# A graph network's last normalised tile: sums and squares by halves, output columns shared 416 to 608

### What is the reference?

```python
x = layernorm(x + L0_gnn_ref(...))                     # relational graph layer
x = layernorm(x + L1_gnn_ref(x, ...))                  # the end of the kernel:

# end of L1_gnn_ref(x, ...)
delta = relu(h @ Wd1 + bd1) @ Wd2 + bd2
L1 = layernorm(x + delta) * out_g + out_b              # rows of D = 1024, eps 1e-5
# and around it
result = layernorm(x + L1)                             # mean and variance of each row
```

### Which lines change?

For the last tile only: the first sum is taken over each bank by itself, the first when its four matmuls are done; the second product and sum are taken by halves; each half's squares are taken about the first half's mean, and the variance is put together from both halves, a correction for the mean, and eps; ScalarE writes and stores columns 0 to 415 and VectorE writes 416 to 1023; ScalarE stores rows 0 to 111 of its columns, and SyncE stores rows 112 to 124 over the whole width.

```diff
+CUT = 416
 ...
         @block.sync
             sp.wait_ge(f_done, T)
-            for rows in row_parts:
-                sp.dma_start(out_t[T - 1][rows, 512:D], ot[rows, (T - 1) % 2, 512:D]).then_inc(out_done[(T - 1) % 2], 16)
+            rows, rest = row_parts
+            sp.dma_start(out_t[T - 1][rows, CUT:D], ot[rows, (T - 1) % 2, CUT:D]).then_inc(out_done[(T - 1) % 2], 16)
+            sp.wait_ge(half_done, 1)
+            sp.dma_start(out_t[T - 1][rest], ot[rest, (T - 1) % 2]).then_inc(out_done[(T - 1) % 2], 16)
 ...
         # ScalarE
-            f_deviation(T - 1)
-
             t, u = T - 1, (T - 1) % 2
+            act.wait_ge(half_mean, 1)
+            act.activation(junk[:, 0:512], s5[:, u, 0:512], ACT.Square, bias=tl[:, 3:4], accum_out=tl[:, 4:5]).then_inc(half_sq, 1)
+            act.wait_ge(f_mv, T)
+            act.activation(junk[:, 512:D], s5[:, u, 512:D], ACT.Square, bias=tl[:, 3:4], accum_out=tl[:, 5:6]).then_inc(f_sq, 1)
+            act.wait_ge(f_sq, T)
+            act.wait_ge(half_bias, 2)
+            act.activation(sd5[:, u, 2:3], tl[:, 5:6], ACT.Sqrt, bias=tl[:, 6:7], scale=1.0 / D).then_inc(f_sd, 1)
+
             act.wait_ge(f_shift, t + 1)
             act.wait_ge(out_done[u], 32 * (t // 2))
-            act.activation(ot[:, u, 0:512], s5[:, u, 0:512], ACT.Identity, scale=rs5[:, u, 1:2],
+            act.activation(ot[:, u, 0:CUT], s5[:, u, 0:CUT], ACT.Identity, scale=rs5[:, u, 1:2],
                            bias=rs5[:, u, 2:3]).then_inc(half_done, 1)
             act.wait_ge(half_done, 1)
-            for rows in row_parts:
-                act.dma_start(out_t[t][rows, 0:512], ot[rows, u, 0:512]).then_inc(out_half, 16)
+            rows = row_parts[0]
+            act.dma_start(out_t[t][rows, 0:CUT], ot[rows, u, 0:CUT]).then_inc(out_half, 16)
 ...
         # TensorE, decode_2
                 if q == 1:
                     ins.then_inc(d2_mm, 1)
+                elif 2 * c + u == T - 1:
+                    ins.then_inc(half_mm, 1)
 ...
         # VectorE
+            def half_sum(t, q, total):
+                u = t % 2
+                part = slice(q * 512, (q + 1) * 512)
+                return dve.scalar_tensor_tensor(s5[:, u, part], pb[0:P, 2 + 2 * u + q], 1.0, x1(t)[:, part], ALU.mult, ALU.add,
+                                                accum_out=total)
+
+            def half_product(t, q, total):
+                u = t % 2
+                part = slice(q * 512, (q + 1) * 512)
+                return dve.scalar_tensor_tensor(s5[:, u, part], w5[:, u, part], rs5[:, u, 0:1], x_bo[:, u, part], ALU.mult,
+                                                ALU.add, accum_out=total)
+
             dve.wait_ge(fin_in, 48)
-            for t in range(T):
+            for t in range(T - 1):
                 decoded(t)
                 if t > 0:
                     last_shift(t - 1)
                 weighed(t)
-            last_shift(T - 1)
-            u = (T - 1) % 2
+            t, u = T - 1, (T - 1) % 2
+            dve.wait_ge(half_mm, 1)
+            dve.wait_ge(xb_done, T)
+            dve.wait_ge(f_done, t - 1)
+            half_sum(t, 0, mv5[:, u, 0:1])
+            last_shift(t - 1)
+            dve.wait_ge(d2_mm, 1 + T)
+            half_sum(t, 1, tl[:, 0:1]).then_inc(o_sum, 1)
+            dve.wait_ge(o_sum, T)
+            dve.tensor_scalar(mv5[:, u, 1:2], mv5[:, u, 0:1], tl[:, 0:1], -1.0 / D, ALU.add, ALU.mult).then_inc(o_mv, 1)
+            dve.wait_ge(o_mv, T)
+            dve.scalar_tensor_tensor(w5[:, u], s5[:, u], mv5[:, u, 1:2], go_b[:], ALU.add, ALU.mult).then_inc(o_gain, 1)
+            dve.wait_ge(o_sd, T)
+            dve.reciprocal(rs5[:, u, 0:1], sd5[:, u, 0:1]).then_inc(o_rstd, 1)
 ...
+            half_product(t, 0, tl[:, 1:2]).then_inc(half_res, 1)
+            dve.wait_ge(half_res, 1)
+            dve.tensor_scalar(tl[:, 3:4], tl[:, 1:2], -1.0 / 512, None, ALU.mult).then_inc(half_mean, 1)
+            half_product(t, 1, tl[:, 2:3]).then_inc(o_res, 1)
+            dve.wait_ge(o_res, T)
+            dve.tensor_scalar(mv5[:, u, 3:4], tl[:, 1:2], tl[:, 2:3], -1.0 / D, ALU.add, ALU.mult).then_inc(f_mv, 1)
 ...
+            dve.tensor_tensor(tl[:, 7:8], mv5[:, u, 3:4], tl[:, 3:4], ALU.subtract).then_inc(half_res, 1)
+            dve.wait_ge(half_res, 2)
+            dve.scalar_tensor_tensor(tl[:, 6:7], tl[:, 7:8], tl[:, 7:8], epsc[:, 0:1], ALU.mult, ALU.subtract).then_inc(half_bias, 1)
+            dve.wait_ge(half_bias, 1)
+            dve.wait_ge(half_sq, 1)
+            dve.scalar_tensor_tensor(tl[:, 6:7], tl[:, 4:5], 1.0 / D, tl[:, 6:7], ALU.mult, ALU.subtract).then_inc(half_bias, 1)
+            last_shift(t)
             dve.wait_ge(f_shift, T)
-            dve.wait_ge(out_done[u], 32 * ((T - 1) // 2))
-            dve.tensor_scalar(ot[:, u, 512:D], s5[:, u, 512:D], rs5[:, u, 1:2], rs5[:, u, 2:3], ALU.mult,
+            dve.wait_ge(out_done[u], 32 * (t // 2))
+            dve.tensor_scalar(ot[:, u, CUT:D], s5[:, u, CUT:D], rs5[:, u, 1:2], rs5[:, u, 2:3], ALU.mult,
                               ALU.add).then_inc(f_done, 1)
```

More of the change, by code:

```diff
@@ L142, in graph_kernel @@
         assert end5 <= adj1
-        (h, wa_s, h_hi, h_lo, zt, st4, small4, mv4, mv5, sd5, rs5), end4 = stack(y_base, [
+        (h, wa_s, h_hi, h_lo, zt, st4, small4, mv4, mv5, sd5, rs5, tl), end4 = stack(y_base, [
             ("h", [P, T, HB], F32), ("wa_s", [128, K2, HB], F32), ("h_hi", [P, T, HB], F32R),
@@ L146, in graph_kernel @@
             ("st4", [P, 2, 6], F32), ("small4", [P, 8], F32), ("mv4", [P, 2, 2], F32),
-            ("mv5", [P, 2, 4], F32), ("sd5", [P, 2, 4], F32), ("rs5", [P, 2, 4], F32)])
+            ("mv5", [P, 2, 4], F32), ("sd5", [P, 2, 4], F32), ("rs5", [P, 2, 4], F32), ("tl", [P, 8], F32)])
         assert end4 <= root_base, (end4, root_base)
@@ L229, in graph_kernel @@
         half_done, out_half = sem("half_done"), sem("out_half")
+        half_mm, half_res, half_mean, half_sq, half_bias = (sem(n) for n in ("half_mm", "half_res", "half_mean", "half_sq",
+                                                                            "half_bias"))
         out_done = [sem(f"out_done{u}") for u in range(2)]
@@ L348, in _ @@
             sp.wait_ge(f_done, T)
-            for rows in row_parts:
-                sp.dma_start(out_t[T - 1][rows, 512:D], ot[rows, (T - 1) % 2, 512:D]).then_inc(out_done[(T - 1) % 2], 16)
+            rows, rest = row_parts
+            sp.dma_start(out_t[T - 1][rows, CUT:D], ot[rows, (T - 1) % 2, CUT:D]).then_inc(out_done[(T - 1) % 2], 16)
+            sp.wait_ge(half_done, 1)
+            sp.dma_start(out_t[T - 1][rest], ot[rest, (T - 1) % 2]).then_inc(out_done[(T - 1) % 2], 16)
             for u in range(2):
                 sp.wait_ge(out_done[u], 32 * T // 2)
-            sp.wait_ge(out_half, 32)
+            sp.wait_ge(out_half, 16)
         @block.gpsimd
@@ L1478, in _ @@
                 weighed(t)
-            last_shift(T - 1)
-            u = (T - 1) % 2
+            t, u = T - 1, (T - 1) % 2
[12 more added lines that the diff above has]
+            dve.reciprocal(rs5[:, u, 0:1], sd5[:, u, 0:1]).then_inc(o_rstd, 1)
+            dve.wait_ge(o_rstd, T)
+            dve.wait_ge(xo_done, T)
+            dve.wait_ge(o_gain, T)
+            half_product(t, 0, tl[:, 1:2]).then_inc(half_res, 1)
[4 more added lines that the diff above has]
+            dve.tensor_scalar(mv5[:, u, 3:4], tl[:, 1:2], tl[:, 2:3], -1.0 / D, ALU.add, ALU.mult).then_inc(f_mv, 1)
+            dve.wait_ge(f_mv, T)
+            dve.wait_ge(half_mean, 1)
+            dve.tensor_tensor(tl[:, 7:8], mv5[:, u, 3:4], tl[:, 3:4], ALU.subtract).then_inc(half_res, 1)
[5 more added lines that the diff above has]
+            last_shift(t)
             dve.wait_ge(f_shift, T)
-            dve.wait_ge(out_done[u], 32 * ((T - 1) // 2))
-            dve.tensor_scalar(ot[:, u, 512:D], s5[:, u, 512:D], rs5[:, u, 1:2], rs5[:, u, 2:3], ALU.mult,
+            dve.wait_ge(out_done[u], 32 * (t // 2))
+            dve.tensor_scalar(ot[:, u, CUT:D], s5[:, u, CUT:D], rs5[:, u, 1:2], rs5[:, u, 2:3], ALU.mult,
                               ALU.add).then_inc(f_done, 1)
```

### Where does the old version spend its time?

The page is one execution under the profiler, slowest core; times in us unless marked ns, Lnnn a source line. Parts: engine busy times, 40 slices in busy tenths (PEclk is TensorE's granted clock), DMA queues, the critical chain, the costliest instruction groups (busy, mean ns, idle before and its releaser), DMA issues.

```text
span 592.0 us, 8385 instructions
## 1 busy us (share of the span) xinstructions
PE 571.5 (97%) x2584; PEld 394.8 (67%) x2584; DVE 391.1 (66%) x1002; ACT 213.9 (36%) x456; POOL 100.8 (17%) x90
## 2 busy tenths in 40 slices
PE   7899999999999999999999999999999999999992
PEld 3555555555567767675888888877877867455540
DVE  8888988888967788888513330018748667755554
ACT  7622233322212555553412221012223133366554
POOL 8300000000000000003075413401202230132230
PEclk9999999999999999999999999999999999999997
DMA  8500111111022212127410000600100100021123
GB/s 249 160 18 20 35 35 35 35 35 35 0 53 62 47 36 70 35 72 202 150 44 0 1 0 1 215 8 1 37 0 0 36 1 0 2 69 60 45 69 104
DMA packets 20848, 30.73 MB, mean 52 GB/s; under 512 B 5393, under 2 KB 15107, under 8 KB 20816
## 3 DMA queue, kind: packets, MB, share of 16 engines
q1 hardware_dynamic: 20662, 30.07, 17.2%
q10 hardware_dynamic: 154, 0.26, 0.1%
HBM read 25.20 MB, written 5.12 MB: 51 GB/s over the span
## 4 chain that ended last, share of the span: by engine, by line
PE 86%; DVE 4%; DMA 2%; issue 2%; DVEq 2%; SPq 1%; ACT 1%; POOL 0%
PE banks L729 14%; PE banks L929 12%; PE banks L1015 12%; PE banks L846 12%; PE banks L816 5%; PE banks L715 5%; PE banks L951 4%; PE banks L941 4%; PE banks L875 4%; PE banks L877 4%; PE banks L856 3%; PE banks L1005 3%; PE banks L820 2%; DVEq L1169 1%; DMA w_all<-in_L_gnn_W_rel 1%
## 5 line engine op out<-in xcount | busy, mean ns | idle before, releaser
L729 PE MATMUL banks<-w_all,xnT 128*125 128x429 f32 x320 | 129.1, 526 | 1.3 <-DMA w_all<-in_L_gnn_W_rel 1.3
L729 PEld LDWEIGHTS banks<-w_all,xnT 128*125 128x125 f32 x320 | 53.8, 188 | 31.8 <-issue 30.8
L846 PE MATMUL banks<-hT,w_s 128*128 128x250 f32 x320 | 68.7, 375 | 0.1
L846 PEld LDWEIGHTS banks<-hT,w_s 128*128 128x128 f32 x320 | 60.2, 189 | 8.9 <-issue 1.9
L875 PE MATMUL banks<-y_hi,adj 125*125 125x288 f32 x200 | 55.2, 304 | 0.6 <-DVE small L1240 0.6
L715 PEld LDWEIGHTS banks<-oh_code,oh_low 125*128 125x128 bf16 x320 | 30.4, 97 | 36.8 <-issue 29.3
L877 PE MATMUL banks<-y_lo,adj 125*125 125x286 f32 x200 | 53.5, 294 | 0.0
L377 POOL TENSOR_SCALAR xh<-x_first,small 125x1024 f32<-125x1024 f32 x6 | 7.4, 1243 | 250.9 <-DVE adj L1268 250.8
L1159 DVE TENSOR_TENSOR oh_code<-iota_c,edge 125x880 bf16<-125x880 f16 x82 | 50.0, 610 | 0.0
L1324 DVE TENSOR_SCALAR hT<-banks,g_c,b_c 128x125 f32<-128x125 f32 x60 | 19.4, 399 | 45.0 <-PE banks L831 45.0
L929 PE MATMUL banks<-adj,h_hi 125*128 125x250 f32 (+1 forms) x180 | 48.1, 366 | 0.0
(11 more groups left out here) (192 smaller groups left out, 914.5 us busy)
## 6 DMA issues: line engine op xcount, KB each, us to landing
xt<-in_x SPq DMA_DIRECT2D x15, 448.0 KB
out_x<-ot SPq DMA_DIRECT2D x9, 448.0 KB
w_s<-in_L_gnn_W SPq DMA_DIRECT2D x5, 512.0 KB, 6.3
w_all<-in_L_gnn_W_rel SPq DMA_DIRECT2D x8, 286.0 KB, 7.4
xn<-in_x SPq DMA_DIRECT2D x5, 448.0 KB
wd_s<-in_L_gnn_Wd SPq DMA_DIRECT2D x1, 2048.0 KB, 14.3
w_all<-in_L_gnn_W_root SPq DMA_DIRECT2D x4, 286.0 KB, 6.2
wo_s<-in_L_gnn_wo_weight SPq DMA_DIRECT2D x1, 1024.0 KB, 6.5
```

Source lines behind the costliest of these rows:

```text
L729: ins = pe.matmul(pb[0:P, 2 + 2 * v + n, 0:FH], xnT[:, u], w_all[:, u, n * FH:(n + 1) * FH], start=(u == 0), stop=(u == KD - 1))
L846: ins = pe.matmul(pb[:, 4 + f % 2, 0:2 * P], w1_s[:, k, f * 128:(f + 1) * 128], hT[:, k], start=(k == 0), stop=(k == KD - 1))
```

### How fast was the old version?

| what | value |
|---|---|
| time, median of 3 runs | 594.02 us |
| the profiled execution's own time | 594.06 us |
| its span in the trace | 592.0 us |
| busy share of the span: TensorE, VectorE, ScalarE | 97%, 66%, 36% |
| granted TensorE clock, mean over the span | 0.995 |
| mean of one last-stage matmul (line 1015, 128x512) | 592 ns |
| last matmul ends, by the chain of waits | 580.55 us |
| square root of the last tile (line 634, second one) | starts 586.62 us, 0.29 us |
| SyncE issues its two stores of the last tile (line 350) | from 587.92 us, 0.76 us together |
| ScalarE issues its two stores (line 699) | from 588.19 us, 1.30 us together |
| SyncE waits for the last stores (line 353) | 2.8 us |

### Faster or slower?

Run time stayed within half a per cent, down by 0.2%.

| | before | after |
|---|---|---|
| median time, 22 runs each | 593.27 us | 592.33 us |
| ratio of the times, 95% interval | | 0.998 (0.9972 to 0.9988) |
| the profiled execution's own time | 594.06 us | 592.51 us |
| its span | 592.0 us | 590.7 us |
| last matmul ends | 580.55 us | 579.87 us |

The change makes the kernel faster by 0.94 us by the medians, and by 0.7 to 1.7 us by the interval of the ratio (0.12 to 0.28% of 594 us). The range on record, 593.0 to 594.0 us, does not hold 592.33.

What follows compares the result with a forecast made beforehand. The prediction took one serial chain on the last tile to bound the end. Earlier first sum, nearly neutral second sum, output passes and a dropped store summed to 0.3 to 0.7 us, likeliest 0.5: 593.5 us, range 593.0 to 594.0.

Steps and rivals of the forecast that it cites:

- The serial chain on the last tile: After TensorE stops at about 580.56 us, VectorE and ScalarE take turns over whole rows, then the store; this bounds the end.
- First sum: Last tile: half summed while TensorE works on the second bank, 0.62 to 0.75 us left of 1.23; mean 0.54 us earlier.
- Second sum and squares: Last tile by halves: overlap against doubled passes; last square root at 586.2 us against 586.62, keeping 0.42 of 0.54 us.
- Output passes of 0.73 and 0.64 us: Last tile's output: ScalarE's pass shrinks from 0.81, VectorE's grows from 0.55; they end 0.5 and 0.3 us earlier.
- Dropped ScalarE store: End of the last tile: doing without ScalarE's second store, of 13 rows, may bring 0.1 to 0.2 us more.
- The transfers of the last 512 KB: Last tile's stores: about 300 GB/s, limited by the engines' rate, not issue; duration stays as from 588.7 to 590.4 us.
- The sum, likeliest 0.5 us: Whole change: total gain of 0.3 to 0.7 us, likeliest 0.5, so 593.5 us.
- The range: Device time of the changed kernel: 593.0 to 594.0 us, with 0.87 chance of staying within 0.2% of before.
- The strongest way to the other side: Last tile: ScalarE, busy with tile 8's output, delays first half squares; small operations and uneven rows add 0.3 us: 594.3 us.

### Why was the prediction right in its path and wrong in its size?

Main cause. The kernel is faster because the last tile's first sum is taken bank by bank, so that only half of it is left when TensorE stops. Alone it moved the last square root from 6.07 to 5.60 us after the last matmul and the end of the span (the tail, in what follows) from 11.45 to 10.94 us, in one trace each; its device time (592.92 us) is not clear of noise. Two kernels that differ in this sum alone, both with the second sum by halves and the output and stores of the kernel before, took 593.02 and 592.05 us. With all of the change the last root starts at 5.56 us and the tail is 10.83 us. The kernel with the whole change took 592.33 us against 593.27, ratio 0.998 (0.9972 to 0.9988).

The forecast was 593.5 us, so it missed by 1.2 us: 0.75 us is the base, and 0.4 us is a gain put at 0.5 us that came out as 0.94. Step by step:

- The serial chain on the last tile bounds the end: right. In the chain of waits after, too, each step from the last matmul to the output pass starts 0.02 to 0.03 us after the one ahead of it. ScalarE's output pass ends 7.01 us after the last matmul instead of 7.60.
- First sum, 0.54 us at the mean: right. The mean started 0.76 us after the last matmul instead of 1.30. A half over 512 columns took 0.69 us where 1024 took 1.23. The operation that joins the halves took 0.21 us instead of 0.15, so ScalarE's squares start 0.47 us earlier relative to the last matmul.
- Second sum and squares, a loss of about 0.12 us: nearly right. Halving these alone moved the square root by 0.04 us to the good, and the lead at the last root was 0.51 us, not 0.42. A half product took 0.75 us where the whole took 1.28, and a half of the squares 0.72 where the whole took 1.15, so what is paid twice eats the overlap. The Trainium skill, "VectorE: DVE Perf Modes", on the TRN2 errata, says that operations of VectorE and ScalarE that read SBUF pay a fixed extra time each, whatever their size; these two pairs agree, as two halves took 0.22 and 0.29 us more than one whole.
- Output passes of 0.73 and 0.64 us: they took 0.73 and 0.60. ScalarE ends 0.59 us earlier, not 0.5.
- Dropped ScalarE store, 0.1 to 0.2 us: it brought nothing that shows. With the output and stores changed alone the last packet of data ends 2.6 us after ScalarE's output pass, as before the change. In the two kernels whose instruction packets disturb no store, one with the old and one with the new stores, this is 2.4 us in both.
- The transfers of the last 512 KB keep their duration: this step failed. They took 2.3 us instead of 2.0 (the prediction read 588.7 to 590.4 us, but one last packet ended at 590.8), since ScalarE's one store took 1.37 us to issue. The same store took 0.39 us in a kernel with the old sums, and 0.39 with the whole change plus sixteen idle ScalarE instructions. These moved an 8 KB instruction packet from 6.7 us after the last matmul, just ahead of the store, to 3.1 us ahead of the matmul's end, and the tail went from 10.83 to 10.3 us.
- Instruction packets: the prediction had no term for them, and they touched both sides. In the kernel before, such a packet came amid the last data; three idle ScalarE instructions moved it away, and the tail fell from 11.45 to 10.8 us with every sum and store unchanged. The changed kernel lost about as much at its store's issue. That the traces show 0.62 us between the two, close to the 0.5 forecast, is therefore in part luck: two losses that the prediction did not know cancel. With neither loss, in the kernels with idle instructions, the tails are 10.8 and 10.3 us: the change itself is worth 0.5 us at the end, by one trace of each.
- The sum, likeliest 0.5 us: right for the tail, too small for the time, since the prediction had no term for what lies outside the span. Device time less span is 1.80 us with the whole change, and 1.95 and 2.08 us before, so 0.15 to 0.28 us came from there. All four kernels with the second sum by halves have about 1.80, the others 1.95 to 2.16. In the eight profiled executions it goes by one 8 KB instruction packet: 2.0 to 2.2 us in the three where it comes after the span's end, 1.8 in the five where none comes there. Idle instructions on ScalarE did not move this packet; VectorE's longer stream is the likely reason, and no run tested it alone. By medians over all runs the span fell from 591.3 and 591.0 us (31 and 23 runs of the kernel before) to 590.55 (22 runs), so by 0.45 to 0.75 us. The two parts together are of the size of the 0.94 us.
- The range: 593.0 to 594.0 stood on 594.02 us for the kernel before, from three runs. In 22 it took 593.27. The forecast ratio, 593.5 to 594.02 or 0.9991, lies just above the measured interval, and by the ratio the bottom of the range was 0.2 us too high. The rest of the miss is the base.
- The strongest way to the other side, ScalarE held by tile 8's output: it was not held. That pass ended at 583.58 us, the first half's mean was ready at 583.62, and the chain of waits to the last root runs over VectorE's second half.

Left open are why a packet near the store lengthens its issue, why one near the last data lengthens the stretch to the end, and what moves the start by about a microsecond from trace to trace.

### What carries over to other kernels?

A reduction that waits for the last matmul should be split by PSUM bank, so that only the last bank's share is left; the gain is the share less what joining costs (here 0.54 us less 0.07). Splitting a later step that two engines pass to each other wins little where the second engine's fixed cost is paid twice. After a change at the end of a kernel, look at the issue time of the last stores and at the instruction packets around them: a few instructions more or fewer can move a packet onto the end, and idle ones placed earlier can move it off. Here that was worth about as much in the tail as the change itself, 0.5 to 0.6 us, on either kernel, each seen in one trace.

### What did the runs show of the hardware that was not expected?

- The issue of ScalarE's first store of the last tile took 0.39 to 0.42 us in five kernels and 1.29, 1.37 and 1.50 in three. In the three, an 8 KB packet of ScalarE's instructions had come within the last microsecond ahead of it. Where it came 3.8 or 10 us ahead, or after the issue, the issue was short. The Trainium skill, "Runtime: NRT & Kernel Launch", on instruction fetch mechanics, has the sequencer fetch blocks by its own DMA queue, with a cost that is "mostly hidden". Here the packet 10 us ahead cost nothing that shows, but the one just ahead of the last store went with 0.9 to 1.1 us more of issue. Why the issue waits is not shown.
- An 8 KB instruction packet amid the last data or right behind them went with 1.1 to 1.2 us from the last data to the end of the span (three traces), and 0.8 to 0.9 us without (five). Moving it away by three idle instructions took the stretch from 1.2 to 0.8 us.
- Three more ScalarE instructions moved its packet by 5.9 us, sixteen by 9.8 us: this fits a packet that comes when the stream gets to a certain place, not at a certain time.
- The device time less the span depends on the kernel: 1.74 to 1.83 us in 22 runs of the whole change, 2.12 to 2.22 in 10 runs with the first sum alone, but 1.75 to 2.18 in 31 runs of the kernel before. In the eight profiled executions it is 1.8 us without an instruction packet after the span's end and 2.0 to 2.2 with one.
